# Blocks in source order: window runs filled up to 64 instead of 128, with halves of two runs sharing a group

## What was changed

In source order a window's run is now filled up to a multiple of 64. Its whole groups lie in a first area; a last half (if there is one) lies in a second area, where two halves of different windows share a group. The static bound falls from 554 to 506 groups, and the second area begins at turn SINGLE = 38, that is at group 456. In the second area TensorE does both windows' products for each group: in an expand with the one-hot matrix split in `apart`, whose middle is zero, so that [half 0, zeros] and [zeros, half 1] are two stationary matrices that add into one PSUM tile; in the collect in source order with the upper and the lower 64 partitions, into sums of their own. The number of a block's place is worked out in more steps (two lookups and a jump), for three chunks at a time. The destination order keeps its 554 groups.

```diff
+def turns_in_areas(engine, single, n, rest, body):
+
+    body(0, True, RC, False, False)
+    with engine.Fori(1, single) as i:
+        body(i, False, RC, False, False)
+    body(single, False, RC, True, False)
+    with engine.Fori(single + 1, n) as i:
+        body(i, False, RC, True, True)
+    if rest:
+        body(n, False, rest, True, True)
...
+    H = P // 2
+    CHUNKS_S = ceil_div(ceil_div((E + W * W * (B - 1)) // B + W * (H - 1), P), CH)
+    NGS = CHUNKS_S * CH
+    TURNS_S, REST_S = CHUNKS_S // RC, CHUNKS_S % RC
+    LAST_S = (TURNS_S, REST_S - 1) if REST_S else (TURNS_S - 1, RC - 1)
+    SINGLE = (2 * NGS - W) // (2 * RG)
...
+                    c.step(dve.tensor_scalar(tot_i[0:W, 1:2], tot_i[0:W, 0:1], P.bit_length() - 1, None,
                                              ALU.logical_shift_right))
-                    c.step(dve.tensor_copy(tot[0:W, 1:2], tot_i[0:W, 0:1]))
-                    mark["groups by src"] = c.n
+                    c.step(dve.tensor_scalar(tot_i[0:W, 2:3], tot_i[0:W, 0:1], H.bit_length() - 1, None,
+                                             ALU.logical_shift_right))
+                    c.step(dve.tensor_copy(tot[0:W, 1:3], tot_i[0:W, 1:3]))
+                    c.step(dve.scalar_tensor_tensor(out=tot[0:W, 2:3], in0=tot[0:W, 1:2], scalar=-2.0,
+                                                    in1=tot[0:W, 2:3], op0=ALU.mult, op1=ALU.add))
+                    mark["groups and halves by src"] = c.n
...
+                    c.step(dve.tensor_scalar(begin[0:W, 1:2], ps[2][0:W, 0:1], 2.0, None, ALU.mult))
+                    c.step(dve.tensor_scalar(begin[0:W, 2:3], ps[5][0:W, 0:1], 2.0, float(2 * SINGLE * RG),
+                                             ALU.mult, ALU.max))
+                    c.step(dve.tensor_tensor(begin[0:W, 2:3], begin[0:W, 2:3], ps[2][0:W, 1:2], ALU.add))
+                    c.step(dve.tensor_tensor(full_end[0:W, :], ps[2][0:W, 0:1], tot[0:W, 1:2], ALU.add))
+                    c.step(dve.scalar_tensor_tensor(out=jump[0:W, :], in0=full_end[0:W, :], scalar=-2.0,
+                                                    in1=begin[0:W, 2:3], op0=ALU.mult, op1=ALU.add))
+                    c(dve.scalar_tensor_tensor(out=shift[0:W, W:W + 1], in0=full_end[0:W, :], scalar=1024.0,
+                                               in1=jump[0:W, :], op0=ALU.mult, op1=ALU.add))
+                    c.step(dve.tensor_scalar(tot[0:W, 0:1], begin[0:W, 1:2], float(H), -BIG, ALU.mult, ALU.add))
...
+                    def rows_of_blocks(i, c0, c1):
+                        act.wait_ge(s_fix, i * RC + c1)
+                        act.copy(row_s[:, c0:c1, :].rearrange("p c g -> p (c g)"),
+                                 idx[:, bass.ds(i * RG + c0 * CH, (c1 - c0) * CH)]).then_inc(s_idx, c1 - c0)
+
                     def turn(i, first, many):
-                        for c in range(many):
-                            fields(i, first, c)
+                        for c0 in range(0, many, HC):
+                            c1 = min(many, c0 + HC)
+                            for c in range(c0, c1):
+                                fields(i, first, c)
+                            rows_of_blocks(i, c0, c1)
...
+                            src_window = recc[:, c, g * B, D + SWIN:D + SWIN + 1]
+                            dve.scalar_tensor_tensor(
+                                out=junk[:, c % HC, g, :], in0=iota1_b[:, 0:W], scalar=src_window,
+                                in1=delta[:, bass.ds(ws[g] * W, W)], op0=ALU.is_equal, op1=ALU.mult,
+                                accum_out=found[:, c, g:g + 1])
                             last = dve.scalar_tensor_tensor(
-                                out=junk[:, g, :], in0=iota1_b[:, 0:W], scalar=recc[:, c, g * B, D + SWIN:D + SWIN + 1],
-                                in1=delta[:, bass.ds(ws[g] * W, W)], op0=ALU.is_equal, op1=ALU.mult,
-                                accum_out=found[:, g:g + 1])
+                                out=junk[:, c % HC, CH + g, :], in0=iota1_b[:, 0:W], scalar=src_window,
+                                in1=delta[:, W * W:(W + 1) * W], op0=ALU.is_equal, op1=ALU.mult,
+                                accum_out=code[:, c, g:g + 1])
...
+                        dve.wait_ge(s_found, i * RC + c1)
+                        dve.tensor_tensor(flat(place), flat(found), number[:, at], ALU.add).then_inc(s_fnd, 1)
+                        dve.tensor_copy(flat(code_i), flat(code)).then_inc(s_fnd, 1)
+                        dve.wait_ge(s_fnd, step(2))
+                        dve.tensor_scalar(flat(ends), flat(code_i), 10, None, ALU.logical_shift_right).then_inc(s_fnd, 1)
+                        dve.tensor_scalar(flat(code_i), flat(code_i), 1023, None, ALU.bitwise_and).then_inc(s_fnd, 1)
+                        dve.wait_ge(s_fnd, step(4))
+                        dve.scalar_tensor_tensor(out=flat(behind), in0=flat(ends), scalar=float(P), in1=flat(place),
+                                                 op0=ALU.mult, op1=ALU.is_le).then_inc(s_fnd, 1)
+                        dve.wait_ge(s_fnd, step(5))
+                        dve.tensor_tensor(flat(behind), flat(behind), flat(code_i), ALU.mult).then_inc(s_jump, 1)
+                        dve.wait_ge(s_jump, i * (RC // HC) + (h + 1))
                         with nc.allow_low_precision(reason="block numbers: whole, below 2^24"):
-                            dve.tensor_tensor(row_s[:, c, :], found[:, :], number[:, at],
-                                              ALU.add).then_inc(s_idx, 1)
-                            dve.tensor_tensor(idx[:, at], found[:, :], number[:, at], ALU.add).then_inc(s_fnd, 1)
-                        dve.wait_ge(s_fnd, n)
+                            dve.scalar_tensor_tensor(out=idx[:, at], in0=flat(behind), scalar=float(H),
+                                                     in1=flat(place), op0=ALU.mult, op1=ALU.add
+                                                     ).then_inc(s_fix, c1 - c0)
...
+                apart = h1_flat[:, 0:RS * CS * 3 * H // 2].bitcast(BF16).rearrange(
+                    "p (q n a e) -> p q n a e", q=RS, n=CS, a=3)
...
+                        def turn(i, first, many, mixed, was_mixed):
+                            if mixed:
+                                ws = windows(PE_ENGINE, win_s, i * (2 * RG), 2 * many * CH)
+                            else:
+                                ws = windows(PE_ENGINE, win_g, i * RG, many * CH)
...
+                                            n_of = half * BH + k
+                                            if mixed:
+                                                products = [(apart[:, c % RS, n_of, q:q + 2, :].rearrange(
+                                                    "p a e -> p (a e)"), ws[2 * (c * CH + g) + q]) for q in range(2)]
                                             else:
-                                                at = k % 2 * (3 * D)
-                                                last = pe.matmul(got[:, u % NW, k // 2, at:at + 3 * D], of,
-                                                                 flat[:, bass.ds(ws[c * CH + g] * (3 * D), 3 * D)],
-                                                                 start=True, stop=True)
+                                                products = [(onehot[:, c % RS, n_of, :], ws[c * CH + g])]
+                                            for q, (of, w) in enumerate(products):
+                                                end = q == len(products) - 1
+                                                if weighted:
+                                                    for j in range(3):
+                                                        last = pe.matmul(
+                                                            rows_at(u, a, k), of,
+                                                            flat[:, bass.ds(w * (3 * width) + j * width, width)],
+                                                            start=j + q == 0, stop=end and j == 2)
+                                                else:
+                                                    at = k % 2 * (3 * D)
+                                                    last = pe.matmul(got[:, u % NW, k // 2, at:at + 3 * D], of,
+                                                                     flat[:, bass.ds(w * (3 * D), 3 * D)],
+                                                                     start=q == 0, stop=end)
...
-                        turns_and_rest(pe, TURNS, REST, turn)
+                        turns_in_areas(pe, SINGLE, TURNS_S, REST_S, turn)
...
+                        def compare(i, first, c, mixed):
                             dve.wait_ge(x_ld[c % RP], (i * per_turn + (ba[c % RP] + c // RP + 1)) * 16)
                             if c >= RS or not first:
                                 dve.wait_ge(x_mm, i * UT + (bu + (c + 1 - RS) * UC))
```

(167 more changed lines are left out.)

127 lines of the change are left out of this document (64 added, 63 removed).

## The program it belongs to

```python
edge_index = stack([src, dst]); N = 12500
h = relu(layernorm(x));  xw = h @ w0
x = x + relu(segment_sum(edge_weight[:, None] * xw[src], dst, N) + b0)
h = relu(layernorm(x))                            # layer 1 goes the other way
gate = silu(edge_attr @ W1.T + b1) @ W2.T + b2
gate = gate + sum(emb[type[src]] * (emb[type[dst]] @ adaptW.T), -1)
msg = gate * h[dst] * (cw * node_vec[dst])[:, None]
agg = segment_sum(msg, src, N) / clip(segment_sum(node_vec[dst], src, N), 1e-8)
x = x + layernorm(h + agg) * gamma + beta
f = relu(layernorm(x))                            # layer 2
x1 = segment_sum(f[src] * edge_weight[:, None], dst, N)
x2 = segment_sum(x1[src] * edge_weight[:, None], dst, N)
x = x + (f + x1 + x2) / 3
t0 = relu(layernorm(x))                           # layer 3, Chebyshev, 3 propagations
prop = lambda h: segment_sum(w[:, None] * h[src], dst, N)   # w = -dis[src]*(src != dst)*dis[dst]
t1 = prop(t0); t2 = 2*prop(t1) - t0; t3 = 2*prop(t2) - t1
x = x + t0@c0 + t1@c1 + t2@c2 + t3@c3 + bias
```

## Where the time went without the edit

| what | value |
|---|---|
| median of 3 executions | 15774.09 us (15731.4 to 15797.77) |
| profiled execution, its own time | 15736.48 us |
| its span | 15734.7 us, 575214 instructions |
| TensorE matmul busy | 10581.7 us, 67% |
| VectorE busy | 12039.8 us, 77% |
| ScalarE busy | 7429.4 us, 47% |
| GpSimd busy | 7936.3 us, 50% |
| granted TensorE clock, mean | 0.802 |
| DMA | 4103.17 MB, mean 261 GB/s |
| line writes of the expand passes (L1402) | 3324 issues, 3580.2 us on GpSimd |

### One profiled run, no edit

The page is one execution under the profiler, slowest core; times in us unless marked ns, Lnnn a source line. Parts: engine busy times, 40 slices in busy tenths (PEclk is TensorE's granted clock), DMA queues, the critical chain, the costliest instruction groups (busy, mean ns, idle before and its releaser), DMA issues. The chain is left out here.

```text
span 15734.7 us, 575214 instructions
## 1 busy us (share of the span) xinstructions
PE 10581.7 (67%) x193059; PEld 8897.1 (57%) x194033; DVE 12039.8 (77%) x25813; ACT 7429.4 (47%) x21241; POOL 7936.3 (50%) x7672
## 2 busy tenths in 40 slices
PE   5677777676630278867775857777785686677668
PEld 4555555555530166755554846666674575566567
DVE  9766666666643377889997898888888878778777
ACT  0111111111112166764444946776684485476467
POOL 0577777777767666303332057327506704722740
PEclk8767777777765599988887979999896797688789
DMA  8343333333357599879998969889898998988987
GB/s 350 109 123 122 123 122 123 123 124 123 123 146 185 114 356 364 300 275 343 336 330 227 372 248 352 296 327 354 288 340 321 360 325 332 380 307 327 383 310 268
DMA packets 1719188, 4103.17 MB, mean 261 GB/s; under 512 B 336706, under 2 KB 625440, under 8 KB 1718294
## 3 DMA queue, kind: packets, MB, share of 16 engines
q1 hardware_dynamic: 1287670, 3065.78, 57.6%
q0 software_dynamic: 431248, 1034.11, 17.0%
q10 hardware_dynamic: 144, 1.60, 0.0%
HBM read 2932.16 MB, written 1702.21 MB: 295 GB/s over the span
## 5 line engine op out<-in xcount | busy, mean ns | idle before, releaser
L1402 POOL DMA_INDIRECT messages<-exp_stage,exp_block_rows x3324 | 3580.2, 1077 | 3953.0 <-ACT exp_stage L1382 1621.6
L845 POOL DMA_INDIRECT records<-rec,row_i x3125 | 3125.2, 1000 | 1441.8 <-issue 806.5
L1260 PE MATMUL exp_rows<-tab,h 128*128 x39888 | 1808.2, 197 | 520.6 <-DVE h L1301 211.8
L1266 PE MATMUL exp_rows<-tab,h 128*128 x13296 | 1435.4, 282 | 947.0 <-ACT exp_stage L1382 646.6
L1260 PEld LDWEIGHTS exp_rows<-tab,h 128*128 128x128 bf16 x39888 | 1566.5, 102 | 876.0 <-issue 729.5
L1266 PEld LDWEIGHTS exp_rows<-tab,h 128*128 128x128 bf16 x13296 | 1211.8, 125 | 1170.3 <-issue 1133.6
L1554 PE MATMUL sum_sums<-sum_slots,sum_onehot 128*128 128x48 bf16 (+1 forms) x53184 | 1532.6, 183 | 271.9 <-DVE sum_onehot L1484 209.5
L1554 PEld LDWEIGHTS sum_sums<-sum_slots,sum_onehot 128*128 128x128 bf16 x53184 | 1447.7, 96 | 373.1 <-issue 344.8
L668 ACT COPY rec<-emeta 128x40 f32 (+1 forms) x625 | 140.5, 225 | 3099.7 <-DMA records<-rec,row_i 3099.7
L739 DVE TENSOR_REDUCE row_i<-rank 128x5 int32<-128x490 f32 x625 | 414.4, 663 | 1218.4 <-ACT rec L668 1217.2
L789 PE MATMUL ps_l<-place_high,turned 98*128 98x98 f16 x3125 | 504.1, 257 | 1207.8 <-DVE place_low L723 1206.5
(11 more groups left out here) (316 smaller groups left out, 25029.1 us busy)
## 6 DMA issues: line engine op xcount, KB each, us to landing
sum_slots<-messages SPq DMA_DIRECT2D x1662, 576.0 KB, 5.6
exp_places<-src_places SPq DMA_DIRECT2D x831, 512.0 KB
slots<-src_places SPq DMA_DIRECT2D x831, 512.0 KB
sum_slots<-messages SPq DMA_DIRECT2D x277, 600.0 KB, 5.7
messages<-zeros SPq DMA_DIRECT2D x124, 1149.0 KB
l_places<-dst_places SPq DMA_DIRECT2D x277, 512.0 KB, 6.2
recc<-records SPq DMA_DIRECT2D x277, 448.0 KB, 4.8
l_gate<-records SPq DMA_DIRECT2D x277, 448.0 KB
```

The source lines that it names most:

```text
L845: pool.indirect_dma_start(rec_dram, bass.IndirectOffsetOnAxis(ap=row_i[:, g, k:k + 1], axis=0), rec[:, g, k, :], None).then_inc(put[g], 16)
L1260: last = pe.matmul(rows_at(u, a, k), of, flat[:, bass.ds(ws[c * CH + g] * (3 * width) + j * width, width)], start=j == 0, stop=j == 2)
L1266: last = pe.matmul(got[:, u % NW, k // 2, at:at + 3 * D], of, flat[:, bass.ds(ws[c * CH + g] * (3 * D), 3 * D)], start=True, stop=True)
L1402: pool.indirect_dma_start(lines, bass.IndirectOffsetOnAxis(ap=row_d[:, c, g:g + 1], axis=0), stage[:, c, g, :], None, element_offset=0 if ...
```

## Forecast, written ahead of the run

Expands were taken to run at a fixed pace per group, with DMA setting about 1.45 us for whole groups in unweighted ones; gains of 75 + 2 x 27 + 28 + 10 = 167 us, a little more, gave 15595 us, range 15440 to 15700.

## Timing with the edit

Change in run time: +4.0%.

The changed kernel is slower. Its median is 16379.96 us (16364.91 to 16404.77) against 15742.11 us of the kernel before on the same chip (15717.92 to 15797.77): a ratio of 1.0398, with a 95% interval of 1.0382 to 1.0415. The forecast was 15595 us.

A forecast was written before the change was run, and what follows sets the result against it.

The forecast's parts named there:

- An expand works at a pace per group, and that pace goes on.: Six expands: about 1.8 us a group in the first, 1.5 weighted, 1.35 unweighted; 48 groups at pace would bring 420 us.
- Whole groups in a row are set by the DMA at about 1.45 us, so an unweighted expand gains only 25 us.: Unweighted expands, 551 KB a whole group against a mean of 512: 725 us against 750, 75 us gained in all.
- The second products of the mixed groups (those shared by two windows) cost 15 to 25 us a weighted pass.: 50 mixed groups of weighted expands: doubled TensorE products put 0.3 to 0.6 us a group over the pace.
- The strongest other way was TensorE at the lower clock in mixed groups, with a time near 15890 us.: Mixed groups 1.2 us over pace each in all six expands, 360 us; no own chance, 0.06 for any slower result.
- The sum.: Whole kernel's gain: 75 + 2 x 27 + 28 + 10 = 167 us, a little more as rings smooth DMA demand.
- The collect's mixed groups cost 0.6 us each over a whole one, as TensorE's work doubles.: Source-order collect: TensorE goes from 0.73 to 1.46 us a group; 50 x 0.6 = 30 of its 40 us gain lost.

## Review

### Why the prediction was wrong

The main cause of the outcome is a register load that the prediction had not priced. TensorE loads the window numbers of a turn's twelve groups before it can issue their products. The change stores two numbers for each group and reads the whole-group area through a view with a stride of two words. In a weighted expand this load went from a median of 1.5 to 6.5 us, TensorE stood still for 6 to 8 us a turn instead of 1.8 to 3.0, and everything behind it waited too. With the numbers of that area side by side and nothing else undone, the kernel took 15469.91 us instead of 16379.96: 910 us. With nothing but the stride brought into the kernel before, it took 16786.34 us (one execution) instead of 15758. Both directions agree. With the table left as the change has it, and 24 neighbouring words loaded in place of twelve with gaps, it took 15828.3 us.

- **An expand works at a pace per group, and that pace goes on.** This step failed. The prediction read 1.8, 1.5 and about 1.35 us a group from the old trace and took them over, as if the head of a turn stayed the same. The register load there had no term in the sum. The line `win_g = ...[:, :, 0]` was in the diff, and the old trace had the load at a median of 1.5 us with about 2.3 us of idle TensorE in each turn. A weighted turn of twelve groups went from 17.6 to 22.6 us on average: 1.9 us a group, not 1.5. Once the load was contiguous the weighted pace held: 339 line writes in 500 us of a weighted expand (1.47 us a group).
- **Whole groups in a row are set by the DMA at about 1.45 us, so an unweighted expand gains only 25 us.** Wrong, though hidden under the larger miss. With the contiguous load, each unweighted expand took 691 to 694 us against 748 to 752: 53 to 59 us gained. Stretches of that kernel follow. A row has its start, end and length in us, the busy us and count of TensorE's matmuls, its weight loads, VectorE, ScalarE and GpSimd (in an expand GpSimd's count is that of the line writes), then the granted clock, the DMA's busy share and GB/s. The first is the collect in its whole area, then the collect in its mixed area, a weighted expand filled and mixed, an unweighted one filled and mixed:

```profile
8650.00:8900.00 250.00, 218.23 (x7313) 202.02 (x7385) 213.80 (x454) 225.55 (x630) 0.00 (x0) 1.00 1.00 371
8940.00:8980.00 40.00, 26.53 (x1668) 26.10 (x1685) 29.91 (x85) 26.05 (x72) 0.00 (x0) 0.94 0.72 231
9200.00:9700.00 500.00, 386.64 (x8449) 306.32 (x8449) 443.45 (x845) 305.92 (x844) 372.31 (x339) 0.90 0.98 374
9810.00:9880.00 70.00, 59.17 (x1607) 52.73 (x1606) 45.42 (x84) 30.59 (x84) 36.48 (x36) 0.93 0.52 176
11800.00:12250.00 450.00, 292.16 (x2605) 249.51 (x2603) 353.42 (x490) 209.24 (x487) 342.51 (x328) 0.67 1.02 404
12350.00:12430.00 80.00, 61.58 (x832) 58.65 (x832) 58.41 (x83) 37.16 (x83) 60.76 (x61) 0.89 0.77 268
```

- The filled unweighted stretch sent 328 groups in 450 us, 1.37 us each, with the DMA at 404 GB/s. In the kernel before it showed a busy share of 1.00 at 385 GB/s, and the prediction took that for a ceiling. The 48 groups that went would be 65 us at 1.35 us each, and 53 to 59 of them came.
- **The second products of the mixed groups (those shared by two windows) cost 15 to 25 us a weighted pass.** Right. With the second product left out, the weighted expands fell by 21 and 24 us, the first by 31, and the unweighted ones by about 2 or less.
- **The strongest other way was TensorE at the lower clock in mixed groups, with a time near 15890 us.** The clock rose there. In the unweighted expand of the kernel with the contiguous load (rows above) the granted clock is 0.67 in the filled part, a mean between the two levels (1.2 and 2.4 GHz), and 0.89 in the mixed part, where TensorE has twice the matmuls. The loss came by a road that was not among the forecast's.
- **The sum.** It had 167 us of gain: 75 in the unweighted expands, 54 in the weighted ones, 28 in the first and 10 in the source-order collect. With the contiguous load the medians differ by 288 us (15758 to 15470). In the two traces the same four terms are 168, 71, 43 and 16 us, from first to last line write or matmul. So the grouping pays more than forecast, most of all where the DMA was thought to hold it back, and the stride cost more than three times that gain.
- **The collect's mixed groups cost 0.6 us each over a whole one, as TensorE's work doubles.** Too much: they cost 0.32 us more, with the rows in the last section.
- **The longer working-out of the blocks' places had no term in the sum.** That was right, though no reason was given. In the stage that sends the places VectorE's busy time went from 234 to 396 us, and the stage stayed at about 730 to 740 us with GpSimd's 554 writes at the same 542 us.

The Trainium skill, page "DMA: Bandwidth & Descriptors", section "Latency and other measured facts", gives a `tensor_load` a floor of about 600 ns. The traces go below it: the shortest loads took 0.55 us for twelve neighbouring numbers, 0.52 us for two, and 0.34 us for the four that VectorE loads for a mixed chunk of the collect. Beside the traffic of an expand, the same instruction took 1.5 us for twelve neighbours and 6.5 us for twelve with gaps, so the measured times, and not the floor, are what to reckon with.

### What to carry to other kernels

When a change alters the layout of a small table that sequencers load registers from, price that load as a step of the loop. Look at its duration in the trace, and keep the numbers of one load next to each other and as few as are needed. Here the signs of it were idle time of TensorE put down to "issue" once a turn, while every engine and the DMA lost share together. A change that loses can hold a gain: put back one small part at a time before it is given up.

### What the runs showed of the hardware

- TensorE's load of twelve numbers, weighted expands, filled part, medians: 1.5 to 1.7 us from neighbouring words, 5.9 to 6.5 us from every second word; 24 neighbours 3.4 us. In the changed kernel's unweighted expands the median with gaps was 7.5 to 7.8 us. In the changed kernel's first expand, which writes the longest lines, the median with gaps was 10.1 us, and 2.6 us in the kernel before without them.
- With fewer bytes moving, in the empty groups at the end of the area, the strided load took 2.9 us, and the one of the kernel before 0.85 us (count, least, median and longest, in an unweighted expand):

```profile
L915 PEldq TENSOR_LOAD <-win_s x4: 2857/2872/2892, 13020.7 to 13065.1; - x4
L868 PEldq TENSOR_LOAD <-win_s x6: 582/847/1483, 12523.3 to 12602.2; - x6
```

- So the time grows along with the DMA's traffic. What in the load waits is open: no run here takes it apart.
- VectorE's load of two numbers took the same with a gap: 0.53 us side by side, 0.51 us with a gap. Its load of four neighbouring numbers, in the mixed area of the collect, took 0.34 to 0.37 us.
- Matmuls on 64 partitions, upper and lower half in turn, follow each other more closely than those on 128. In the collect with the contiguous load, these are the groups by form in a stretch of 250 us with whole groups and in one of 40 us with mixed groups:

```profile
L1688 PE MATMUL sum_sums<-sum_slots,sum_onehot 128*128 128x50 bf16 x7238 | 209.5, 184 | 31.8 <-DVE sum_onehot L1616 31.4
```

```profile
L1688 PE MATMUL sum_sums<-sum_slots,sum_onehot 64*128 64x50 bf16 x1523 | 25.1, 185 | 16.1 <-issue 13.2 <-DVE sum_onehot L1616 3.0
```

That is 29 ns of TensorE's time a matmul on 128 rows (209.5 / 7238) and 16 ns on 64 (25.1 / 1523). The Trainium skill, page "TensorEngine Tiling (Array Packing)", section "Theoretical Speedup", has up to twice the rate for a contraction of 64 or less, and these rows agree. With twice the matmuls a mixed group has about 0.79 us of TensorE's time (48 of 16.5 ns) against 0.69 (24 of 28.9). The mixed collect groups came to 1.15 us each (40 us for 1668 / 48 groups) against 0.83 us for whole ones (250 us for 7238 / 24). That is 0.32 us more and not the 0.6 us that the prediction took; most of it is idle time of TensorE, 13 of 16 us of it put down to "issue".
